# Expert results stored block by block in a linear table and gathered by token, in place of a scatter by token

## The diff under test

A result is now stored as it is, without its gate, by SyncE with a plain DMA for each four blocks, into a table in the order of the slots; the waits on the ring are by quads. GpSimd gathers, for each tile of 128 tokens and each of the two choices, 128 rows of this table by the slots that the routing computed, into the buffer of pairs. VectorE multiplies them by the gates (kept in a tile `gate_of`) as it adds them to x, and the output is stored in 16 parts where it was 8. Rows of both tables are 128 values wide (they were 130 in the first), the rows in SBUF are held once and not twice, and one more home for weights lies in `wb` in place of one in `zeros`. The sums of the first four chunks come after blocks 104, 109, 116 and 124.

The diff, cut to its core:

```diff
@@ -61,9 +60,8 @@
 SUM_PARTS = 4
-SUM_AT = [max(n + 11, BLOCKS - TURN + 2 * SUM_PARTS + SUM_PARTS * c) for c, n in enumerate(DONE_AT)]
-SUM_AFTER = {at + part: (c, part) for c, at in enumerate(SUM_AT) for part in range(SUM_PARTS) if at + SUM_PARTS <= BLOCKS}
-STORED_TO = {c: sum(at + SUM_PARTS < n + 5 for at in SUM_AT) for c, n in enumerate(DONE_AT)}
+SUM_AT = (104, 109, 116, 124)
+SUM_AFTER = {at + part: (c, part) for c, at in enumerate(SUM_AT) for part in range(SUM_PARTS)}
 assert BLOCKS == 128 and BLOCKS % TURN == 0 and TURNS == LATE
...
@@ -72,8 +70,8 @@
-    rows_dram = nc.dram_tensor("dispatched_rows", [ROWS, RW], F32)
-    pair_out = nc.dram_tensor("pair_out", [K * N, D], F32)
+    rows_dram = nc.dram_tensor("dispatched_rows", [ROWS, D], F32)
+    y_dram = nc.dram_tensor("expert_rows", [ROWS, D], F32)
...
@@ -206,17 +204,15 @@
         gates_staged = sem("gates_staged")
-        bias_added, rows_copied, slots_ready, gates_set = (
-            sem("bias_added"), sem("rows_copied"), sem("slots_ready"), sem("gates_set"))
+        bias_added, rows_copied, slots_ready = sem("bias_added"), sem("rows_copied"), sem("slots_ready")
         dispatched = sem("dispatched")
...
         xb_in = [sem(f"xb_in{s}") for s in range(QUADS)]
-        xb_free = sem("xb_free")
         wb_in = [sem(f"wb_in{s}") for s in range(TURN)]
...
         y_done, y_ready = sem("y_done"), sem("y_ready")
-        y_out = [sem(f"y_out{s}") for s in range(YRING)]
-        pairs_in = [sem(f"pairs_in{i}") for i in range(OUTS)]
+        y_out = [sem(f"y_out{s}") for s in range(QUADS)]
+        pairs_in = [sem(f"pairs_in{i}") for i in range(2 * OUTS)]
         f_step, stored = sem("f_step"), sem("stored")
...
@@ -265,19 +261,18 @@
-            pv = pair_out.ap().rearrange("(k t p) d -> p k t d", k=K, p=P)
+            yv = y_dram.ap().rearrange("(l u p) c -> l p u c", u=QUAD, p=P)
             ov = out.rearrange("(t p) d -> p t d", p=P)
-            def load_pairs(c):
-                for m in range(YRING):
-                    sp.wait_ge(y_out[m], 16 * (DONE_AT[c] // YRING + (m < DONE_AT[c] % YRING)))
-                ts = slice(c * TPC, (c + 1) * TPC)
-                for k in range(K):
-                    sp.dma_start(pairs_sb[:, k, ts, :], pv[:, k, ts, :]).then_inc(pairs_in[c], 16)
-
-            def store(c):
-                ts = slice(c * TPC, (c + 1) * TPC)
-                sp.wait_ge(f_step, SUM_PARTS * (c + 1))
+            def store_quad(i, q):
+
+                sp.wait_ge(y_ready, TURN * i + QUAD * (q + 1))
+                sp.dma_start(yv[bass.ds(TURN // QUAD * i + q, 1), :, :, :].rearrange("o p u c -> p (o u) c"),
+                             y_sb[:, q % QUADS * QUAD:(q % QUADS + 1) * QUAD, :]).then_inc(y_out[q % QUADS], 16)
+
+            def store(c, half):
+                ts = slice(c * TPC + half * TAIL, c * TPC + (half + 1) * TAIL)
+                sp.wait_ge(f_step, SUM_PARTS * c + K * (half + 1))
                 sp.dma_start(ov[:, ts, :], x_sb[:, ts, :]).then_inc(stored, 16)
...
@@ -294,6 +289,8 @@
                     sp.dma_start(weights(m, 0, WCOLS), w_experts[bass.ds(experts[m % LOOKUP], 1), :, :].rearrange(
                         "o p c -> p (o c)")).then_inc(wb_in[m], 16)
+                    if m % QUAD == QUAD - 1 and (not isinstance(i, int) or i >= 1):
+                        store_quad(i - 1, m // QUAD)
             sp.wait_ge(experts_known, 1)
...
@@ -303,15 +300,12 @@
                 load_turn(i)
             load_turn(TURNS - 1)
-            stores = 0
+            for q in range(TURN // QUAD):
+                store_quad(TURNS - 1, q)
             for c in range(OUTS):
-                load_pairs(c)
-                while stores < STORED_TO[c]:
-                    store(stores)
-                    stores += 1
-            for c in range(stores, OUTS):
-                store(c)
-            sp.wait_ge(stored, 16 * OUTS)
+                for half in range(2):
+                    store(c, half)
+            sp.wait_ge(stored, 16 * 2 * OUTS)
         @block.gpsimd
...
@@ -321,23 +315,26 @@
             for j in range(CHUNKS):
                 pool.wait_ge(slots_ready, j + 1)
-                pool.wait_ge(gates_set, j + 1)
                 pool.wait_ge(rows_copied, j + 1)
                 first, tiles = (j * TPC, TPC) if j < WHOLE else (WHOLE * TPC + (j - WHOLE) * TAIL, TAIL)
...
                         pool.indirect_dma_start(
                             out=rows_dram[:, :], out_offset=bass.IndirectOffsetOnAxis(ap=slot_of[:, k, t:t + 1], axis=0),
-                            in_=rows_sb[:, k, t, :], in_offset=None, bounds_check=ROWS - 1,
+                            in_=rows_sb[:, t, :], in_offset=None, bounds_check=ROWS - 1,
                             oob_is_err=False).then_inc(dispatched, 16)
-            for n in range(BLOCKS):
-                m = n % YRING
-                pool.wait_ge(y_ready, n + 1)
-                pool.indirect_dma_start(
-                    out=pair_out[:, :], out_offset=bass.IndirectOffsetOnAxis(ap=y_to[:, m:m + 1], axis=0),
-                    in_=y_sb[:, m, :], in_offset=None, bounds_check=K * N - 1, oob_is_err=False).then_inc(y_out[m], 16)
+            for c in range(OUTS):
+                quads = DONE_AT[c] // QUAD
+                for s in range(QUADS):
+                    pool.wait_ge(y_out[s], 16 * (quads // QUADS + (s < quads % QUADS)))
+                for t in range(c * TPC, (c + 1) * TPC):
+                    for k in range(K):
+                        pool.indirect_dma_start(
+                            out=pairs_sb[:, k, t, :], out_offset=None, in_=y_dram[0:DONE_AT[c] * P, :],
+                            in_offset=bass.IndirectOffsetOnAxis(ap=slot_of[:, k, t:t + 1], axis=0), bounds_check=DONE_AT[c] * P - 1,
+                            oob_is_err=False).then_inc(pairs_in[t // TAIL], 16)
         @block.scalar
...
@@ -369,9 +366,7 @@
                 act.copy(xln_t[:, 0:tiles * P], xlnt_ps[:, 0:tiles * P]).then_inc(xlnt_copied, 1)
-                for k in range(K):
-                    last = act.copy(rows_sb[:, k, bass.ds(first, tiles), 0:D], xln[:, 0:tiles, :])
-                last.then_inc(rows_copied, 1)
+                act.copy(rows_sb[:, bass.ds(first, tiles), :], xln[:, 0:tiles, :]).then_inc(rows_copied, 1)
                 act.wait_ge(gap_ready, j + 1)
...
@@ -405,7 +400,7 @@
                         if not isinstance(load, int) or load >= QUADS:
-                            act.wait_ge(xb_free, load - QUADS + 1)
+                            act.wait_ge(xbt_done, QUAD * (load - QUADS + 1))
                         load_rows(load, (q + AHEAD) % QUADS)
...
@@ -567,7 +560,7 @@
                 rstep(dve.tensor_tensor(gates[:, 1, qs], ex[:, qs], gates[:, 0, qs], ALU.mult))
                 after()
-                dve.tensor_copy(rows_sb[:, :, bass.ds(first, tiles), D], gates[:, :, qs]).then_inc(gates_set, 1)
+                dve.tensor_copy(gate_of[:, :, bass.ds(first, tiles)], gates[:, :, qs])
...
@@ -673,29 +666,25 @@
                     y = m % YRING
                     ring = RINGS * i + m // YRING
-                    if m % QUAD == 0:
-                        dve.wait_ge(xb_in[y // QUAD], 16 * (ring + 1))
-                        if not isinstance(ring, int) or ring >= 1:
-                            for u in range(QUAD):
-                                dve.wait_ge(y_out[y + u], 16 * ring)
-
-                        dve.tensor_scalar(y_to[:, y:y + QUAD], xb[:, y // QUAD, :, D + 1], -1.0, float(K * N), ALU.mult, ALU.add)
+                    if m % QUAD == 0 and (not isinstance(ring, int) or ring >= 1):
+                        dve.wait_ge(y_out[y // QUAD], 16 * ring)
                     dve.wait_ge(y_done, n + 1)
-                    dve.tensor_scalar(y_sb[:, y, :], bank[4 + m % 2][:, 0:D], xb[:, y // QUAD, y % QUAD, D:D + 1], None,
-                                      ALU.mult).then_inc(y_ready, 1)
-                    if m % QUAD == QUAD - 1:
-                        dve.engine_nop().then_inc(xb_free, 1)
+                    dve.tensor_copy(y_sb[:, y, :], bank[4 + m % 2][:, 0:D]).then_inc(y_ready, 1)
             def finish_part(c, part):
-                k, half = part // 2, part % 2
-                ts = slice(c * TPC + half * TAIL, c * TPC + (half + 1) * TAIL)
+                half, k = part // K, part % K
+                first = c * TPC + half * TAIL
                 if part == 0:
-                    dve.wait_ge(pairs_in[c], 16 * K)
                     dve.wait_ge(bias_added, 2 * (c + 1))
-                if k == 1:
-                    dve.wait_ge(f_step, SUM_PARTS * c + half + 1)
-                dve.tensor_tensor(x_sb[:, ts, :], x_sb[:, ts, :], pairs_sb[:, k, ts, :], ALU.add).then_inc(f_step, 1)
+                if k == 0:
+                    dve.wait_ge(pairs_in[2 * c + half], 16 * K * TAIL)
+                else:
+                    dve.wait_ge(f_step, SUM_PARTS * c + part)
+                for t in range(first, first + TAIL):
```

(23 more changed lines are left out.)

## What the kernel has to compute

```
x: [4096, 128]; adj: [4096, 4096]; 64 experts, 128 -> 256 -> 128, the best 2 for each token
x = x + adj @ (layernorm(x) @ W.T + b)
xf = layernorm(x)
topk_logits, topk_idx = top_k(xf @ Wr + br, 2)
gates = softmax(topk_logits)                     # combine[token, expert]
for e in range(64):
    y = relu(xf @ W1[e] + b1[e]) @ W2[e] + b2[e]
    out = out + combine[:, e:e+1] * y
return x + out
```

## The kernel as it stood

| | |
|---|---|
| median of 3 runs | 469.39 us (468.1, 469.39, 470.39) |
| span of the profiled execution | 468.8 us |
| PE / DVE / ACT / POOL busy | 409.6 / 239.3 / 143.6 / 191.3 us |
| L338, the 128 indirect stores of results | 125.3 us busy, 979 ns each |
| L329, the 64 indirect stores of token rows | 63.7 us busy, 995 ns each |
| data moved | 135.54 MB, mean 289 GB/s |

### Its profile

One profiled execution on the slowest core, in us unless ns is written; L12 is line 12 of the kernel. 1 busy time (PEld: TensorE's weight loads), 2 busy tenths in 40 slices (PEclk: granted clock), 3 DMA queues, 4 the chain that ended last, 5 costly groups with the idle time before them and its releaser, 6 DMA issues.

```text
span 468.8 us, 8059 instructions
## 1 busy us (share of the span) xinstructions
PE 409.6 (87%) x2112; PEld 283.1 (60%) x2112; DVE 239.3 (51%) x1081; ACT 143.6 (31%) x379; POOL 191.3 (41%) x198
## 2 busy tenths in 40 slices
PE   3799999999999999999999657999998988879620
PEld 2455444444444544445587535999997878869610
DVE  6572136436365362663676873465564454439521
ACT  3222220131201312012122221466564545526400
POOL 1000000004716024060244412577777777777771
PEclk9899999999999999999999955899999999989955
DMA  7999999999989889788822993799999999935333
GB/s 216 411 380 425 424 371 421 384 383 358 347 322 310 287 298 336 292 303 289 291 103 58 379 352 92 229 333 366 365 363 337 307 305 289 271 103 154 106 91 112
DMA packets 69646, 135.54 MB, mean 289 GB/s; under 512 B 8555, under 2 KB 41863, under 8 KB 60400
## 3 DMA queue, kind: packets, MB, share of 16 engines
q1 hardware_dynamic: 46576, 118.18, 70.7%
q10 hardware_dynamic: 16896, 8.52, 6.9%
q0 software_dynamic: 6144, 8.50, 5.1%
HBM read 116.06 MB, written 23.27 MB: 297 GB/s over the span
## 4 chain that ended last, share of the span: by engine, by line
PE 67%; DMA 12%; DVE 7%; issue 6%; POOL 5%; SPq 2%; POOLq 0%; ACT 0%; DVEq 0%
PE acc L716 35%; DMA pair_out<-h_sb,y_to 8%; PE bank L848 7%; PE bank L858 7%; PE acc L736 6%; POOL pair_out L338 4%; PE acc L813 3%; PE bank L841 2%; PE bank L759 2%; DMA adj_sb<-adj_t 2%; DMA adj_sb<-pair_out 1%; SPq L228 1%; PE bank L729 1%; PE bank L753 1%; PE bank L747 1%
## 5 line engine op out<-in xcount | busy, mean ns | idle before, releaser
L716 PE MATMUL acc<-adj_sb,h_sb 128*128 128x512 f32 x384 | 169.7, 594 | 0.0
L329 POOL DMA_INDIRECT dispatched_rows<-rows_sb,slot_of x64 | 63.7, 995 | 218.5 <-DMA dispatched_rows<-zeros 107.4
L338 POOL DMA_INDIRECT pair_out<-h_sb,y_to x128 | 125.3, 979 | 49.3 <-issue 26.3
L716 PEld LDWEIGHTS acc<-adj_sb,h_sb 128*128 128x128 f32 x384 | 71.1, 190 | 80.4 <-issue 80.4
L684 DVE TENSOR_SCALAR h_sb<-bank,xb 128x128 f32<-128x128 f32 x128 | 44.8, 350 | 43.8 <-PE bank L858 42.0
L415 ACT ACTIVATE hid_t<-bank,adj_sb 128x128 f32<-128x128 f32 x120 | 37.5, 363 | 30.0 <-PE bank L848 28.1
L848 PE MATMUL bank<-xb_t,adj_sb 128*128 128x128 f32 x240 | 37.1, 277 | 1.7 <-DVE xb_t L657 1.4
L657 DVE COPY xb_t<-bank 128x128 f32<-128x128 f32 x128 | 36.2, 283 | 4.7 <-PE bank L841 4.3
L841 PE MATMUL bank<-cst,xb 128*128 128x128 f32 x128 | 35.6, 280 | 1.8 <-DMA xb<-dispatched_rows 1.8
L858 PE MATMUL bank<-adj_sb,hid_t 128*128 128x128 f32 x240 | 37.0, 277 | 0.0
L736 PE MATMUL acc<-adj_sb,h_sb 128*128 128x512 f32 x64 | 33.3, 618 | 2.7 <-DMA adj_sb<-adj_t 2.7
(11 more groups left out here) (125 smaller groups left out, 487.0 us busy)
## 6 DMA issues: line engine op xcount, KB each, us to landing
adj_sb<-adj_t SPq DMA_DIRECT2D x56, 1024.0 KB, 8.0
adj_sb<-w_experts SPq DMA_DIRECT2D x60, 257.0 KB, 4.5
wb<-w_experts SPq DMA_DIRECT2D x40, 257.0 KB, 4.5
dispatched_rows<-zeros SPq DMA_DIRECT2D x8, 1040.0 KB, 11.1
xb<-dispatched_rows ACTq DMA_DIRECT2D x32, 260.0 KB
adj_sb<-adj_tail SPq DMA_DIRECT2D x8, 1024.0 KB, 5.5
zeros<-w_experts SPq DMA_DIRECT2D x16, 257.0 KB, 4.4
adj_sb<-pair_out SPq DMA_DIRECT2D x16, 256.0 KB, 3.4
```

The source lines that it names most:

```text
L329: pool.indirect_dma_start(out=rows_dram[:, :], out_offset=bass.IndirectOffsetOnAxis(ap=slot_of[:, k, t:t + 1], axis=0), in_=rows_sb[:, k, ...
L338: pool.indirect_dma_start(out=pair_out[:, :], out_offset=bass.IndirectOffsetOnAxis(ap=y_to[:, m:m + 1], axis=0), in_=y_sb[:, m, :], in_off ...
L716: last = pe.matmul(bank_acc[:, :], h_sb[:, c, :], adj_sb[:, s, i, :], start=(c == 0), stop=(c == TILES - 1))
```

## A guess before measuring

GpSimd's train was taken to bound the end: first gather at 374 us, plus 64 x 1.28 to 456, then landing, products and output to about 463. Predicted 463.0 us, between 458.5 and 469.5.

## Measured

Faster: a run takes 0.9% less time than it did.

The changed kernel takes 466.06 us (median of 18 runs, 461.39 to 468.51), the kernel before in the same comparison 469.96 us (18 runs, 468.1 to 472.16). The ratio is 0.991, with a 95% interval of 0.9894 to 0.9927: 0.7 to 1.1% less time, about 4 us. The ratio leaves out the two slowest runs of the changed kernel (468.51 us each), which lie over 1.5% above its fastest. The profiled execution took 466.73 us and its span in the trace is 464.9 us; the 1.8 us between them are outside the span. The same holds for the kernel before: in 14 later runs of it the time lies 1.8 to 2.0 us above the span, so its profiled execution, with a span of 468.8 us, took an estimated 470.7 us and not 468.8.

A forecast was written before the change was run, and what follows sets the result against it.

The forecast's parts named there:

- half the descriptors would not mean half the time: On GpSimd, 64 gathers replace 128 stores, but start only after block 72; two or three us of its train are won.
- the blocks would end near 430: With SyncE emptying the ring four blocks at a time, blocks keep TensorE's pace, about 1.05 us, ending near 430, not 448.
- first result evicted: Start of the expert blocks, from which the sum counts 71 blocks: 294.6 us.
- pace of a block up to block 72: Time per expert block at TensorE's pace with the bias work: about 1.05 us.
- block 72 evicted: Blocks 0 to 71, needed by the first gathers, are done at 294.6 + 71 x 1.05 = 369 us.
- store landed, first gather: GpSimd's gathers begin at 374 us, once the store of the first blocks' results has landed.
- 64 gathers: GpSimd's train after the first blocks: 64 x 1.28 us, from 374 to 456, ending last.
- The landing of the store: Between the first blocks' results at 369 and the first gather: about 5 us.
- The tail: After the last gather: landing about 2.5 us, last two products with the gate 0.7, output some 4; end about 463.
- two or three us of GpSimd's train would be won as well: GpSimd's indirect DMAs end two or three us sooner, a gain besides the reload of the pairs.
- The strongest way to the other side: On GpSimd a gather costs 1.45 us, not 1.28: 64 take 11 us longer, end 474; no separate chance given.
- The weaker one: Result stores queue behind 257 KB weight loads; block 72 lands some us later, shifting the end one for one; no separate chance.

## Afterwards

### Why the prediction was right

The forecast was 463.0 us, between 458.5 and 469.5, faster by over 0.5%; the change measured 466.06 against 469.96 us, ratio 0.991. The main cause of the outcome: in both kernels a train of indirect DMAs on GpSimd is the last thing to end, the last of them starting at 458.5 us before and at 458.4 us after, and of the 3.9 us between the two profiled spans 3.4 are the reload of the token pairs from HBM by SyncE, which no longer stands between the last indirect DMA and the last sums (6.08 us from start to start before, 2.65 after). Taking only the last reload out of the kernel before gave 466.2 us against 469.2 (ratio 0.9916), within the intervals the whole gain of the change; putting a reload back behind the gathers of the changed kernel gave 470.3 us (ratio 1.0027), and none of it was left. That the two trains end within 0.2 us of each other follows from no rule: two amounts of some 80 us, one saved and one lost, happen to be equal. In spans the forecast gain was 5.8 us (468.8 to 463.0) and the measured one 3.9: the train was to end 3.5 us sooner and did not, and what follows it was 1.7 us shorter than forecast.

**That half the descriptors would not mean half the time** held. 128 stores began at 294.9 and came every 1.29 us; 64 gathers come every 1.31 us but begin at 376.0. The 64 indirect DMAs saved are worth about 82 us of GpSimd, and the wait for block 72, by which the gathers start later, takes 81 of them back. With the gathers begun 16 blocks earlier the span fell from 464.9 to 449.0 us, nearly as much as 16 blocks take; with half as many gathers it fell to 442.9 (one run each, moves of 16 and 22 us where the changed kernel's runs scatter over 7).

**That the blocks would end near 430** held: the last result is evicted at 427.6 where it was 448.2. SyncE's transfers of four blocks empty the ring fast enough: before, VectorE waited 21.8 us in 13 waits for stores to leave the ring, and 4.4 us for a reload just before the last blocks; in the changed kernel it waits for the ring not once. The end of the blocks is not seen in the time, because the gathers take until 459.4; it showed only where half of the gathers were left out. But the faster pace counts up to block 72, the last that the first gathers need: its result was evicted at 368.6, where it was 373.4 before. At the former pace the gathers would have started, and ended, some 4.8 us later, and the gain would have been gone. This is an estimate from the two traces and from the run with an earlier start, in which the start came through one for one; no run slowed the blocks down.

**The terms of the sum**, of which most were off by a little, and not all to the same side:

| term | forecast | measured |
|---|---|---|
| first result evicted | 294.6 | 293.3 |
| pace of a block up to block 72 | 1.05 | 1.06 |
| block 72 evicted | 369 | 368.6 |
| store landed, first gather | 374 | 376.0 |
| 64 gathers | 82 | 83.4 |
| from their end to the end of the span | 7 | 5.5 |
| span | 463 | 464.9 |
| outside the span | not counted | 1.8 |

Block 72 came out right by two errors that cancel: the blocks started 1.3 us sooner than the sum has them, and 71 of them took 0.8 us more. The landing of the store was mis-sized: it was taken as 5 us, the longest that a store of 64 KB took before; the store of 256 KB, issued at 369.10, let the first gather go at 375.96, 6.9 us later, under a DMA share of 1.09. The tail was taken too long by 1.7 us: landing, products and output took 5.5 us. The forecast had added some 2.5 us for the landing to the end of the last gather's issue, where the 2.65 us to the sums count from its start, and some 4 us for the output, where 4.2 us in the kernel before are the last sums and the output together (464.62 to 468.8); with two products in place of four (0.7 for 1.27 us) it erred the other way. A sum of span times was then given as a device time, which lies 1.8 us above the span in the profiled execution: 1.8 of the 3.1 us between forecast and measurement are none of the mechanism.

**That two or three us of GpSimd's train would be won as well** was wrong: the train ends at the same time. The 2.0 us of the slower landing and the 1.5 us by which 64 gathers took longer than 64 x 1.28 used them up.

**The strongest way to the other side**, a gather at 1.45 us of GpSimd, did not come about: a gather takes 0.998 us and 0.30 between two, the store took 0.972 and 0.30. The weaker one, the stores of results queued behind the weight loads, came about in its small form, the 2 us of the landing. That load on the DMA engines and not the store's size makes it long is seen in the same 256 KB stores: from 340 to 400 us they land in 6.6 us in the median, after 400, where the DMA share falls to 0.70 and below, in 2.7. That it is the weight loads was not tested alone. The Trainium skill, "SBUF — State Buffer", section "SBUF: two separate sides", names a way in which it could have been worse: the descriptors of a DMA issued by GpSimd wait while VectorE works in a 2-port mode, as a float32 copy from SBUF to SBUF does. Here VectorE's copies beside the gathers come out of PSUM, but for one of 0.3 us, so the page's case hardly arises, and no such wait shows: 16 gathers take 15.43 us of GpSimd in 20 us, both where VectorE is busy for 9.7 and where it is busy for 16.1 of them.

### What to carry to other kernels

Write the end of a kernel as start of the last train, count times interval, and what follows it. A change that halves the count but lets the train start only when data from later is there can leave its end where it was; both terms have to be read before the saving is believed.

Read what stands behind the last instruction of the limiting engine, too. A round trip through HBM there costs its full latency once, here 3.4 us, however small it is in the sum of busy times.

When an engine off the path finishes 20 us earlier and the kernel doesn't, the saved time is still there to be fetched. Here it could be had by fewer gathers or an earlier first one: the kernel waits for 72 blocks whatever the input, and each of the 16 blocks by which the wait was lowered in one run was worth a block's time (15.9 us in all). That run bounded the gathers to the rows stored by then, so a kernel that is to hold for every input needs another way to lower it.

Ask of such a gain up to which block it matters. Here the blocks before the first gather set the end, and those behind it do not.

### What the runs showed of the hardware

The landing of a transfer grew with the load. From 340 to 400 us the DMA share is 1.08 to 1.09, the engines move 372 to 381 GB/s, and a store of 256 KB takes 5.2 to 8.4 us to land, 6.6 in the median; after 400 us it takes 2.2 to 3.6, 2.7 in the median. TensorE is busy for at least 19.8 of 20 us in the same stretch; weights are loaded up to 32 blocks ahead. Where another engine waits for just one such store, it pays all of it: the first gather started 6.9 us after the issue of the store that it needs.

An indirect gather from HBM into SBUF costs GpSimd as much as an indirect store within 3% (998 against 972 ns for 128 rows of 512 bytes), and this cost didn't change with the load of the DMA engines (16 gathers take 15.43 us of GpSimd at a share of 1.08 and at 0.70). Its landing takes 2.4 to 2.7 us from 450 us on, at a share of 0.27. The Trainium skill, "DMA: Bandwidth & Descriptors", section "Anatomy of one DMA — SWDGE (gpsimd) path", gives about 2.0 us fixed and the bytes at 436 GB/s behind them. From that page's figures the estimate for 64 KB is 2.15 us; the shortest landings in the traces, 2.1 for a store and 2.4 for a gather, agree with it nearly, and the 4.9 to 5.9 us of the gathers from 392 to 400, with the share still at 1.08, show that here it holds only without load.

It stays open why the changed kernel's time varies between 461.4 and 468.5 us from run to run where the kernel before varies between 468.1 and 472.2. The first gather started at 376.0, 374.7 and 374.4 us in the three profiles that have it after block 72. The landing of the store is not what differs to that side: from its issue to the first gather it took 6.9, 7.5 and 6.9 us. Block 72's result was evicted at 368.6, 366.7 and 367.1, and the first result at 293.3, 291.8 and 292.7, so part of the difference arises ahead of the blocks. Why is open.
